# One stream for the shared FFN of a routed FFN kernel, and a scatter that follows its tiles

## What was changed

PE computes the shared FFN as one stream: up tile n is followed by step n - 2 of the down products, which adds one slice k of the hidden features to all four down tiles of the batch. The four down tiles are held in banks 2, 3, 4 and 7 over the whole batch, and the up tiles alternate between two banks instead of three. A new semaphore counts the down steps; ACT writes a slice of the hidden tile when the step of the batch before has read it. The scatter's wait for landed transfers after every second group is gone; instead POOL waits ahead of each fourth transfer g for up tile 5 + 3g/4, and for all transfers at the end. DVE computes all weights ahead of its first evacuation. The last quarter of w1 is loaded two experts at a time, as the steps of the last batch free the down weights, and no longer behind the wait for the scatter.

```diff
@@ -380,9 +380,13 @@
             sp.wait_ge(S['up_mm'], KS * B)
             load_w1(1)
             load_w1(2)
+            for k in range(0, KS, 2):
+                if k + 2 < KS:
+                    sp.wait_ge(S['down_step'], (KS - 1) * (B - 1) + k + 2)
+                else:
+                    sp.wait_ge(S['down_mm'], K * B)
+                sp.dma_start(W1[:, E - KS + k:E - KS + k + 2], w1[:, E - KS + k:E - KS + k + 2]).then_inc(S['w1_loaded'], 16)
             sp.wait_ge(S['scattered'], 16 * NT * TOPK)
-            sp.wait_ge(S['down_mm'], K * B)
-            load_w1(3)
             for i in range(4):
                 xg_load(sp, i, i, 0)
 
@@ -429,10 +433,12 @@
                 if n % TT == 0:
                     pool.wait_ge(S['weighed'], n // TT + 1)
                 for j in range(TOPK):
+                    g = (n * TOPK + j) // 4
+                    if j % 4 == 0:
+                        pool.wait_ge(S['up_mm'], 5 + 3 * g // 4)
                     pool.indirect_dma_start(rows_in, bass.IndirectOffsetOnAxis(ap=POSU[:, n, j:j + 1], axis=0),
                                             XLR[:, n], None).then_inc(S['scattered'], 16)
-                if n % 2:
-                    pool.wait_ge(S['scattered'], 16 * TOPK * (n + 1))
+            pool.wait_ge(S['scattered'], 16 * TOPK * NT)
 
             pool.wait_ge(S['sums_zeroed'], 16 * RING)
             for i in range(NP):
@@ -446,6 +452,7 @@
                                             YO[:, i % 4, c], None, compute_op=ALU.add)\
                         .then_inc(y_added[g % RING], 16)
 
+        DOWN_BANK = (2, 3, 4, 7)
         FG_BANK = [n % 3 if n < 8 else 5 + n % 3 for n in range(NT)]
 
         def fg_tiles(pe, tiles):
@@ -482,28 +489,32 @@
                     ins = pe.matmul(out, w[:, k, m * P:(m + 1) * P], x[k], start=(k == 0), stop=(k == kt - 1))
                 return ins
 
-            def shared(b, between=lambda: None, after=KS - 1):
-
-                if b == 0:
+            def up(n):
+
+                b, m = divmod(n, KS)
+                if n == 0:
                     pe.wait_ge(S['up_loaded'], 16)
-                if b < B - 1:
+                if m == 0 and b < B - 1:
                     pe.wait_ge(xs_in[b], 16)
-                for m in range(KS):
-
-                    n = KS * b + m
-                    if n >= 3:
-                        pe.wait_ge(S['up_relu'], n - 2)
-                    product(bank(n % 3), UPW, [XS[:, b, k] for k in range(K)], m, K).then_inc(S['up_mm'], 1)
-                    if m == after:
-                        between()
-                pe.wait_ge(S['up_ready'], KS // 2 * (b + 1))
-                if b == 0:
+                if n >= 2:
+                    pe.wait_ge(S['up_relu'], n - 1)
+                product(bank(n % 2), UPW, [XS[:, b, k] for k in range(K)], m, K).then_inc(S['up_mm'], 1)
+
+            def down(n):
+
+                b, k = divmod(n, KS)
+                pe.wait_ge(S['up_ready'], n // 2 + 1)
+                if n == 0:
                     pe.wait_ge(S['down_loaded'], 16)
                 for m in range(K):
-                    n = K * b + m
-                    if n >= 2:
-                        pe.wait_ge(S['down_evac'], n - 1)
-                    product(bank(3 + n % 2), DOWNW, [HS[:, k] for k in range(KS)], m, KS).then_inc(S['down_mm'], 1)
+                    if k == 0 and b:
+                        pe.wait_ge(S['down_evac'], K * (b - 1) + m + 1)
+                    ins = pe.matmul(bank(DOWN_BANK[m]), DOWNW[:, k, m * P:(m + 1) * P], HS[:, k],
+                                    start=(k == 0), stop=(k == KS - 1))
+                    if k == KS - 1:
+                        ins.then_inc(S['down_mm'], 1)
+                if k < KS - 1:
+                    ins.then_inc(S['down_step'], 1)
 
             fg_tiles(pe, range(8, NT))
             def ranks():
@@ -514,11 +525,15 @@
                 pe.matmul(bank(6), ones, SEL.rearrange("p n e -> p (n e)"), start=True, stop=True)\
                   .then_inc(S['ranked'], 1)
 
-            shared(0, ranks, 5)
-            shared(1)
-            shared(2)
-            shared(3)
-
+            for n in range(KS * B + 2):
+                if n < KS * B:
+                    up(n)
+                if n == 2:
+                    pe.wait_ge(S['rows_copied'], NT)
+                if n >= 2:
+                    down(n - 2)
+                if n == 3:
+                    ranks()
 
             def experts(i):
                 return [nc.values_load(EBU[0:1, bass.ds(2 * i + c, 1)], engines=(mybir.EngineType.PE,), min_val=0,
@@ -587,7 +602,7 @@
                     if not (first and q == 0):
                         at(m2, -1, known[q - 1])
 
-            pe.wait_ge(S['w1_loaded'], 64)
+            pe.wait_ge(S['w1_loaded'], 16 * (3 + KS // 2))
             pe.wait_ge(S['w2_loaded'], 64)
             pe.wait_ge(S['routed'], 2)
             pe.wait_ge(S['down_evac'], K * B)
@@ -636,9 +651,11 @@
                 for m in range(KS):
                     n = KS * b + m
                     act.wait_ge(S['up_mm'], n + 1)
-                    if m == 0 and b:
+                    if b and m < KS - 1:
+                        act.wait_ge(S['down_step'], (KS - 1) * (b - 1) + m + 1)
+                    elif b:
                         act.wait_ge(S['down_mm'], K * b)
-                    act.activation(HS[:, m], bank(n % 3), ACT.Relu).then_inc(S['up_relu'], 1)
+                    act.activation(HS[:, m], bank(n % 2), ACT.Relu).then_inc(S['up_relu'], 1)
                     if m % 2:
                         act.wait_ge(S['up_relu'], n + 1)
                         act.activation(HS[:, m - 1:m + 1], HS[:, m - 1:m + 1], ACT.Square).then_inc(S['up_ready'], 1)
@@ -789,19 +806,14 @@
                 did(dve.tensor_tensor(EQ3[:, of], EQ3[:, of], shares, ALU.mult))
                 dve.tensor_reduce(XLR[:, of, AT_W:AT_W + TOPK], EQ3[:, of], AX.X, ALU.add).then_inc(S['weighed'], 1)
 
-            weigh(0)
-            weigh(1)
-            down_tile(dve, 0, 0)
-            weigh(2)
-            down_tile(dve, 0, 1)
-            weigh(3)
-            down_tile(dve, 0, 2)
+            for g in range(B):
+                weigh(g)
             ends = ENDB.rearrange("p (o e) -> p o e", o=1).to_broadcast([P, NB, E])
             dve.wait_ge(S['weighed'], NT // TT)
             did(dve.tensor_tensor(EBL, ends, ICOL.rearrange("p (i o) -> p i o", o=1).to_broadcast([P, NB, E]), ALU.is_le))
-            down_tile(dve, 0, 3)
             did(dve.tensor_reduce(EBF, EBL, AX.X, ALU.add))
             dve.tensor_scalar(EBU, EBF, float(E - 1), None, ALU.min).then_inc(S['routed'], 1)
+            down(dve, 0)
             down(dve, 1)
             down(dve, 2)
             down(dve, 3)
@@ -878,7 +890,7 @@
         def down_tile(dve, b, m):
             n = K * b + m
             dve.wait_ge(S['down_mm'], n + 1)
-            dve.tensor_tensor(XN[:, b, m], XN[:, b, m], bank(3 + n % 2), ALU.add).then_inc(S['down_evac'], 1)
+            dve.tensor_tensor(XN[:, b, m], XN[:, b, m], bank(DOWN_BANK[m]), ALU.add).then_inc(S['down_evac'], 1)
 
         def down(dve, b):
             for m in range(K):
```

More of the change, by code:

```diff
@@ L214, in build @@
             dve_step act_step sp_settled
-            up_loaded down_loaded fg_loaded bias_loaded fg_mm logits_copied rows_copied sig_ready
+            up_loaded down_loaded down_step fg_loaded bias_loaded fg_mm logits_copied rows_copied sig_ready
             selected ranked routed ident_ready slots_zeroed0 slots_zeroed1 sums_zeroed zero_ready scattered
```

## The program it belongs to

```python
x = x + attn(bi_wkv(x, f, f, w, u, cond), ...)      # the front; x is (4, 512, 512) fp32
xs = bi_wkv(x, f, f, w2, u2, cond)                  # input of the FFN, 2048 tokens of 512
# FFN: E 32 experts, TOP_K 8, H 512, LAT 256, INTER 256, SHARED_INTER 1024
scores = sigmoid(xs @ gate_w.T)
topi   = top 8 experts of the best 2 of 4 groups, by scores + gate_bias
wsel   = 2.5 * scores[topi] / sum(scores[topi])
x_lat  = xs @ fc1_w.T
h      = square(relu(einsum('tl,eil->eti', x_lat, w1))) * cw.T[:, :, None]
routed = einsum('eti,eli->tl', h, w2) @ fc2_w.T
shared = square(relu(xs @ shared_up_w.T)) @ shared_down_w.T
out    = x + shared + routed
```

## Where the time went without the edit

| what | before |
|---|---|
| time, median of 3 runs | 1359.28 us (1354.29 to 1361.68) |
| the profiled execution's own time | 1352.41 us |
| its span | 1350.3 us |
| PE busy | 1116.4 us (83%) |
| DVE busy | 735.2 us (54%) |
| POOL busy | 596.8 us (44%) |
| ACT busy | 461.3 us (34%) |
| mean granted clock of PE | 0.929 |

### One profiled run, no edit

The page is one execution under the profiler, slowest core; times in us unless marked ns, Lnnn a source line. Parts: engine busy times, 40 slices in busy tenths (PEclk is TensorE's granted clock), DMA queues, the critical chain, the costliest instruction groups (busy, mean ns, idle before and its releaser), DMA issues.

```text
span 1350.3 us, 14142 instructions
## 1 busy us (share of the span) xinstructions
PE 1116.4 (83%) x3686; PEld 653.3 (48%) x3687; DVE 735.2 (54%) x1387; ACT 461.3 (34%) x694; POOL 596.8 (44%) x461
## 2 busy tenths in 40 slices
PE   0374599989987999699999941997999999999928
PEld 0131244333433444345444410444888888888813
DVE  8574478988989899533880000002444444444425
ACT  3352356436545644241202010020333343333400
POOL 3222214642463256300066776400677777777720
PEclk9887799999988999799999965997999999999959
DMA  3969901003000203113029422133677777777684
GB/s 125 313 197 354 345 3 44 25 16 109 16 23 8 78 17 123 43 32 125 1 73 370 154 105 102 68 125 119 119 124 128 130 128 126 122 128 130 86 224 175
DMA packets 126786, 159.67 MB, mean 118 GB/s; under 512 B 8736, under 2 KB 103968, under 8 KB 126752
## 3 DMA queue, kind: packets, MB, share of 16 engines
q1 hardware_dynamic: 97568, 119.93, 28.8%
q0 software_dynamic: 29184, 39.34, 15.7%
HBM read 80.72 MB, written 78.51 MB: 118 GB/s over the span
## 4 chain that ended last, share of the span: by engine, by line
PE 57%; DVE 19%; issue 9%; DMA 5%; SPq 3%; ACT 3%; another core or an unknown queue 3%; POOL 1%; DVEq 0%; POOLq 0%; ACTq 0%
PE banks L482 17%; PE banks L545 10%; PE banks L566 10%; PE banks L1547 8%; DMA arena<-fT 4%; DVE arena L1323 3%; DVE arena L1420 3%; PE banks L535 3%; PE banks L556 3%; PE banks L1565 2%; PE banks L1572 1%; DVE arena L1304 1%; PE banks L465 1%; DVE arena L1331 1%
## 5 line engine op out<-in xcount | busy, mean ns | idle before, releaser
L1547 PE MATMUL banks<-arena 128*128 128x512 f32 x896 | 392.2, 598 | 29.7 <-ACT arena L1078 19.1
L445 POOL DMA_INDIRECT sums<-arena x160 | 249.6, 1560 | 177.0 <-ACT arena L670 147.3
L482 PE MATMUL banks<-arena 128*128 128x512 f32 x576 | 260.2, 613 | 56.4 <-issue 49.9
L1547 PEld LDWEIGHTS banks<-arena 128*128 128x128 f32 x896 | 171.7, 192 | 248.1 <-issue 226.1
L482 PEld LDWEIGHTS banks<-arena 128*128 128x128 f32 x576 | 112.3, 197 | 201.4 <-issue 192.0
L432 POOL DMA_INDIRECT slots_in<-arena x128 | 130.5, 1019 | 103.1 <-DVE arena L790 47.6
L545 PE MATMUL banks<-arena 128*128 x640 | 153.3, 383 | 0.0
L566 PE MATMUL banks<-arena 128*128 x640 | 151.2, 379 | 0.0
L881 DVE TENSOR_TENSOR arena<-arena,banks 128x512 f32<-128x512 f32 x16 | 10.9, 687 | 213.7 <-PE banks L482 110.5
L1565 PE MATMUL banks<-arena 128*128 128x512 f32 (+1 forms) x64 | 45.0, 867 | 95.1 <-DVE arena L1386 71.0
L545 PEld LDWEIGHTS banks<-arena 128*128 128x128 f32 x640 | 116.7, 192 | 13.2 <-issue 0.4
(11 more groups left out here) (177 smaller groups left out, 1285.3 us busy)
## 6 DMA issues: line engine op xcount, KB each, us to landing
slots_in<-arena SPq DMA_DIRECT2D x8, 2800.0 KB, 18.2
arena<-slots_in SPq DMA_DIRECT2D x80, 280.0 KB, 3.3
sums<-arena SPq DMA_DIRECT2D x4, 2176.0 KB, 20.5
arena<-fT SPq DMA_DIRECT2D x32, 256.0 KB, 2.6
arena<-xT SPq DMA_DIRECT2D x8, 1024.0 KB, 5.6
arena<-w2T SPq DMA_DIRECT2D x4, 2048.0 KB
arena<-w1T SPq DMA_DIRECT2D x4, 2048.0 KB
arena<-sums SPq DMA_DIRECT2D x16, 512.0 KB, 8.8
```

The source lines that it names most:

```text
L445: pool.indirect_dma_start(sums[g % RING], bass.IndirectOffsetOnAxis(ap=DESTU[:, g:g + 1], axis=0), YO[:, i % 4, c], None, compute_op=ALU.add)\
L482: ins = pe.matmul(out, w[:, k, m * P:(m + 1) * P], x[k], start=(k == 0), stop=(k == kt - 1))
L1547: ins = pe.matmul(out, w[:, k, m * P:(m + 1) * P], x[:, k], start=(k == 0), stop=(k == kt - 1))
```

## Forecast, written ahead of the run

PE was taken to set the length of the shared FFN beside POOL's scatter. Saving 60 us and giving back 4 nets 56, 1359 - 56 = 1303 us; predicted 1305 us, 8 in 10 between 1287 and 1342 us.

## Timing with the edit

The kernel now needs 3.0% less time.

| | kernel before | changed kernel |
|---|---|---|
| median of 8 runs each, same chip | 1360.09 us (1354.29 to 1363.24) | 1318.57 us (1317.49 to 1321.66) |
| the profiled execution's own time | 1352.41 us | 1321.89 us |
| its span | 1350.3 us | 1319.8 us |
| mean granted clock of PE | 0.929 | 0.941 |

The ratio of the times is 0.9699, with a 95% interval of 0.9681 to 0.9717: 41.5 us faster. The two profiled executions stand only 30.5 us apart, since that of before was quicker than its eight runs and that of the changed kernel slower than its eight. What is read from the two traces accounts for 30.5 us.

A forecast was written before the change was run, and what follows sets the result against it.

The forecast's parts named there:

- the long stall: In batch 2's up tiles of the shared FFN, about 54 us of some 62 us lost, while POOL issues scatter transfers.
- what makes PE's signals late: In batch 2's up tiles, ACT gets PE's signals 15 and 16 us apart; the cause was called not shown.
- the tile waits are at POOL's own pace and stop it only if PE lags: In POOL's scatter, four transfers per 5.15 us, just POOL's own pace; hardly slowed, still ending near 850 us.
- the stall would vanish nearly whole: In the shared FFN, the stall goes nearly whole, so the FFN ends at about 865 us.
- the turn waits between up and down go: In the shared FFN, interleaving removes PE's waits for the square at turns, part of the loss beyond about 54 us.
- The 2 us set aside for DVE's first evacuations: In the shared FFN, 2 us lost where DVE's weights come before its first evacuations.
- loads of w1 now bunched behind the last up tile give some back: At the FFN's end, 6 MB of w1 need 17 us; experts start about 13 us after it, 4 us given back.
- The strongest way to the other side: In FFN and scatter, any dose slows PE, coupling spreads the stall over 32 tiles: 1395 us; chance of slower 0.08.
- The sum: Over the whole kernel, 60 us saved and 4 given back, 56 us net.

## Review

### Why the prediction was right on the whole, and where it was too hopeful

The main cause of the 41.5 us gained (1360.1 to 1318.6 us) is that the change cuts short the stretches in which POOL's scatter slows PE's matrix products. From its first up tile to the end of its last evacuation, the shared FFN took 284.7 us in the kernel before, of which some 62 us were lost, and 253.8 us in the changed kernel, of which 31 us were lost. Of the 31 us saved some 7 are the four turns from up to down tiles, at 1.77 us each, and the rest the shorter slow stretches (an estimate from the two traces). With the whole scatter moved behind the FFN it took 222.3 us and lost nothing. With the scatter beside it and no brake at all the kernel took 1406.6 us where the kernel before took 1342.0 us on the same chip, and products followed each other at 2.80 us instead of 0.43 us.

- **That the long stall belongs to the scatter running beside the FFN** was taken over from the timing of the waits, and is shown now: no transfer, no gap. The prediction left open what makes PE's signals late. It is not the signals but the products: in the kernel without a brake 16 records at 2.80 us make 44.8 us, and the relus stood 44.80 us apart. (The prediction's 15 and 16 us between the signals are ACT's idle times; the relus stood 16.8 us apart, and the batch lost 53 us and not 54.) The Trainium skill ("Perfetto Trace Analysis", Tensor Engine Instruction) says that the end of a TensorE instruction in a profile is an estimate; the trace agrees: an up tile of the kernel before is recorded from 792.4 to 798.7 us, and its relu started at 837.3 us. With products that follow each other at 2.80 us, the recorded starts of that tile must lie ahead of the work too.
- **That the tile waits are at POOL's own pace and stop it only if PE lags** held: POOL paused five times, the longest for 4.4 us at 748 us, 3.2 us at 783 us and 3.7 us at 829 us, each time until a late tile was done. The last transfer starts at 865.3 us in both kernels, and not near 850 us as the prediction had it; that both agree is a coincidence of two sums of pauses of some 14 us each. Without the tile waits, and with the old waits for landed transfers after every 16 transfers, the stream took 1340.3 us where the kernel before took 1342.0 us (ratio 0.9984, 0.9965 to 1.0002). So the gain hangs on the tile waits, if the changed kernel takes on that chip what it took on the two others (1318.6 and 1317.0 us). The waits alone, in the old order of the FFN, made the kernel slower (1353.9 against 1342.0 us, ratio 1.0098): up tiles finish in bursts there, so POOL is let go for long and then held for 29 us. Here it takes the stream, with an up tile every 6.9 us, to make the count of up tiles a measure of PE's progress. The change is one thing, not two gains that add up.
- **That the stall would vanish nearly whole** is the step that failed. The prediction had the FFN end at about 865 us with 2 us of losses; its last product ended at 894.4 us, and 31 us of losses remain, as gaps of 11.2, 5.1, 4.4 and 3.5 us, and some 7 us at the lower clock after them. The count of tiles only stops POOL when PE is already slow, and lets it go at once when the late tile is done. POOL issued without a break from 697 to 741 us, relus were late behind the one at 715 us, and the first brake came at 741 us. In the changed kernel with a wait for landed transfers after every fourth in place of the tile waits, which pauses POOL by 1.5 us whether PE lags or not, no gap was left in the FFN (222.3 us), but the scatter ended so much later that the experts started 22.1 us later and the kernel took 22.1 us more (1339.1 against 1317.0 us). The old waits after every sixteen transfers, in the same stream, did not keep PE whole: it slowed down from 763 us on.
- **That the turn waits between up and down go** held. The kernel before shows PE idle for 1.77 us at such turns, the changed kernel nothing of the kind. It was a small term. The 2 us set aside for DVE's first evacuations were not needed: relus stood 6.9 us apart across them.
- **That loads of w1 now bunched behind the last up tile give some back** was right in sign: the experts start 11.1 us after the last product instead of 9.4 us, so 1.7 us were given back where 4 were set aside (the prediction had 13 us in place of 9.2).
- **The strongest way to the other side** (scatter slows PE in any dose and the coupling spreads this over all tiles) did not come: after each pause PE went on at 6.9 us for a tile and its step. But the slowed product is real: without POOL's brake the same stream took 1406.6 us, if on another chip than the 1318.6 us.
- The sum gave 56 us. The profiled pair shows 30.5, the medians 41.5, and on another chip they were 27.8 us apart (1344.7 and 1317.0 us). The changed kernel is the same on both, and the kernel before is not: on that other chip one of its seven executions took 1314.5 us, less than the changed kernel. That the measured gain came as near to the 56 us as it did is in part luck of the chip. Only one trace of the kernel before is at hand, of one of its quicker executions on the first chip (1352.4 us); that the missing 11 us, and the difference between the chips, lie in the length of the slow stretch is argued and not shown.

What stays open is what POOL's transfers and PE's products share. It is not the load of the DMA engines, since relus came on time, 6.9 us apart, beside a share of 1.05 (705 to 720 us of the changed kernel) and of 0.86 (720 to 740 us of the stream with a pause after every sixteen transfers), and late at 0.29 to 0.31, and with the 8 MB of w2 moved away the first slow stretch stayed (22.6 us between two relus against 24.7 us). The Trainium skill ("DMA: Bandwidth & Descriptors", SWDGE vs HWDGE vs iDMA) says that POOL writes the descriptors of such transfers to rings in SBUF, which the DMA engines then read; whether this bears on PE's products no run here shows. Nor is it shown why it takes some 25 to 60 transfers until PE slows down, or whether short groups of transfers are what helps: a plain slower rate was not tried. With a pause after every fourth, transfers started every 1.64 us on average away from the loads, and PE stayed whole; in the slow stretch of the stream with a pause after every sixteen they started every 1.36 us.

### What to carry to other kernels

Where a stream of indirect transfers from POOL runs beside matrix products, compare the length of the stretch with that of the products alone, and try the stretch with the transfers moved away: it shows at once what they cost. If they cost something, hold them back before the products slow down (here a pause of 1.5 us after every four kept the products whole), and set the time that the transfers then end later against what the products gain: here the kernel took 22.1 us more with that pause than with the tile waits. Tie them to the products' progress only if that progress comes in even steps. And where a kernel's time differs between chips or executions while that of its rival doesn't, a gain measured on one chip is not a fixed number.

### What was not expected of the hardware

- A 128x128 by 128x512 fp32 record takes 0.43 us and was stretched to 2.80 us by nothing but 128-row scatters issued by POOL every 1.27 us.
- It takes a while to start: relus were on time for the first 35 us of a scatter without waits, for the first 83 us with a pause after every 16 transfers (5.2, 4.7 and then 1.5 us longer than usual), and for all of the 183 us that the FFN ran beside a scatter with a pause after every four.
- Recorded starts of products seem to run up to 16 records or more ahead of the work (products at 2.80 us, and a tile recorded until 798.7 us whose relu started at 837.3 us), so a PE that looks idle and waits for ACT may be the one that is late. Two engines that wait for the same signal and go on together tell it.
